# Layer 0's state sums moved from three steps back to two, small pieces placed anew, and the start of the experts loaded in another order

## The edit

TensorE's list in a step now ends with the sum of chunk m - 2, where it was m - 3. The small pieces of all engines are placed at other steps, some moved from behind to ahead of the main operation. In the tail, the first expert's W1 is loaded, split and awaited in two halves, the store of the last normed rows waits until W1 is in, and the two loads of z (2 MB) are issued behind the biases b1 and b2. 

Of the small pieces, these of TensorE and GpSimd feed one another (the step of 32, and whether the piece stands before or beside the main operation); j1 is layer 1's model of the same sequence:

| piece | before the change | after it |
|---|---|---|
| TensorE d_times_u, tile 1 | 3 beside | 4 before |
| TensorE d_times_u, tile 2 | 12 before | 11 beside |
| TensorE d_times_u, tile 3 | 20 before | 20 before |
| TensorE d_times_u, next tile 0 | 29 before | 27 before |
| TensorE in_proj(j1), tiles 0 to 3 | 2, 3, 4, 4 beside | 1 beside, 3 beside, 4 before, 4 beside |
| GpSimd make_q0, tile 1 | 1 beside | 3 before |
| GpSimd make_q0, tile 2 | 11 beside | 14 beside |
| GpSimd make_q0, tile 3 | 20 before | 21 before |
| GpSimd make_q0, next tile 0 | 26 beside | 27 beside |
| GpSimd add_x, tiles 0, 1, 2 | 14, 31, 31 beside | 10 beside, 20 before, 31 beside |

The diff is cut; the pieces of ScalarE, VectorE and the queue, which change place too, are left out of it.

```diff
--- before.py
+++ after.py
...
+    W1_PARTS = 2
+    CR_W1 = W1_PARTS
...
             sp.wait_ge(w2_lo, w + CR_ONE)
-            sp.dma_start(stage, d["w1"][bass.ds(e, 1), :, k * FG:k * FG + FG].rearrange("o (k p) f -> p (o k) f", p=P)).then_inc(w1_in, 16)
+            parts, rows = (1, DM) if w else (W1_PARTS, DM // W1_PARTS)
+            for h in range(parts):
+                sp.dma_start(stage[:, rows // P * h:rows // P * (h + 1)], d["w1"][bass.ds(e, 1), rows * h:rows * h + rows, k * FG:k * FG + FG].rearrange("o (k p) f -> p (o k) f", p=P)).then_inc(w1_in if h == parts - 1 else w1_first, 16)
...
         up_weights(sp.value_load(d["sel"][0:1, 0:1], min_val=0, max_val=E - 1), 0, 0)
+
+        sp.wait_ge(w1_in, 16)
         store_xT(NB - 1)
...
         end_phase(sp, 1)
-        sp.wait_ge(x_out, 32)
-        for b in range(HB):
-            sp.dma_start(x_sb[:, HTILES + TT * b:HTILES + TT * b + TT, :], d["z"][b].rearrange("t p d -> p t d")).then_inc(x_back, 16)
...
                 sp.dma_start(b1s[:, :], d["b1"][bass.ds(e, 1)].rearrange("o p f -> p (o f)")).then_inc(b1_in, 16)
                 sp.dma_start(b2b[:, i], d["b2"][bass.ds(e, 1)].to_broadcast([P, DM])).then_inc(b2_in, 16)
+                if j == 0:
+                    sp.wait_ge(x_out, 32)
+                    for b in range(HB):
+                        sp.dma_start(x_sb[:, HTILES + TT * b:HTILES + TT * b + TT, :], d["z"][b].rearrange("t p d -> p t d")).then_inc(x_back, 16)
...
              before(b, s)
-            if m >= 3:
-                sum_states(m - 3)
+            if m >= 2:
+                sum_states(m - 2)
             beside(b, s)
-        for m in range(STEPS - 3, STEPS):
+        for m in range(STEPS - 2, STEPS):
             sum_states(m)
...
 -        pe.wait_ge(w1_in, 16)
+        pe.wait_ge(w1_first, 16)
         warm(bank[0], WARM_LOAD)
...
-                    pe.wait_ge(w1_lo, w + 1 + CR_ONE)
+                    pe.wait_ge(w1_lo, w + 1 + CR_W1 if w else 1 + CR_ONE)
...
                             for kd in range(KD):
+                                if w == 0 and n == 0 and kd == KD // W1_PARTS:
+                                    pe.wait_ge(w1_lo, W1_PARTS + CR_ONE)
                                 last = mm3(bank[n % 2][:, :], [w1g[:, a, kd, f * P:f * P + P] for a in range(2)],
...
-        split_hi(w1_in, 16, w1g[:, 0], stage, up_done, CR_UP, w1_hi)
+        for h in range(W1_PARTS):
+            part = slice(KD // W1_PARTS * h, KD // W1_PARTS * (h + 1))
+            split_hi(w1_in if h == W1_PARTS - 1 else w1_first, 16, w1g[:, 0, part], stage[:, part], up_done, CR_UP, w1_hi)
...
-        lo_weights(w1_hi, 1, w1g, w1_lo)
+        for h in range(W1_PARTS):
+            lo_weights(w1_hi, h + 1, w1g, w1_lo, slice(KD // W1_PARTS * h, KD // W1_PARTS * (h + 1)))
```

More of the change, by code:

```diff
@@ L249, in build @@
     b2_used = sem("b2_used")
+    w1_first = sem("w1_first")
     w1_hi, w1_lo, w2_hi, w2_lo = sem("w1_hi"), sem("w1_lo"), sem("w2_hi"), sem("w2_lo")
@@ L436, in _ @@
             more = b + 1 < NB
+            load_dtw(j1)
             next_had(8 * b)
             if more:
+                load_ctx(b + 1)
                 load_inw(j0)
             next_had(8 * b + 1)
[L441 to L448, removed]
             if 1 <= b <= 2:
                 store_x(b - 1)
+            store_bc1(b)
+            if more:
+                load_xpw(j0)
+            next_had(8 * b + 2)
+            store_d1(b, 0)
+            next_had(8 * b + 3)
             if more:
                 load_dtw(j0)
-            store_u1(b)
             next_had(8 * b + 4)
@@ L457, in _ @@
                 store_c(b + 1)
+                load_b(b + 1, 2)
                 load_c(b + 1, 0)
-                load_b(b + 1, 2)
+            next_had(8 * b + 5)
             if 1 <= b <= 2:
@@ L462, in _ @@
             if more:
+                load_c(b + 1, 1)
                 load_b(b + 1, 5)
-                load_c(b + 1, 1)
-            next_had(8 * b + 5)
+            store_u1(b)
+            next_had(8 * b + 6)
             if more:
                 load_c(b + 1, 2)
-            next_had(8 * b + 6)
+            if b:
+                store_xT(b - 1)
             if more:
@@ L789, in before @@
             more = b + 1 < NB
-            if s == 1:
-                dt_proj(2 * b, 3)
+            if s == 0:
+                dt_proj(2 * b, 2)
+            if s == 3:
+                hadamard(8 * b + 0)
+            if s == 4:
+                in_proj(j1, 2)
+                d_times_u(ET * b + 1)
+            if s == 5:
+                turn_z(b, 0)
             if s == 6:
                 hadamard(8 * b + 1)
+                turn_z(b, 1)
             if s == 8:
-                turn_z(b, 1)
                 turn_z(b, 2)
             if s == 9:
-                turn_q(b, 3)
-            if s == 10:
-                turn_z(b, 3)
+                turn_q(b, 2)
             if s == 12:
-                d_times_u(ET * b + 2)
+                hadamard(8 * b + 2)
+            if s == 13:
                 dt_proj(j1, 0)
[L804 to L850, removed]
                 dt_proj(j1, 1)
@@ L858, in beside @@
             if s == 17:
+                hadamard(8 * b + 3)
+            if s == 18:
+                if more:
+                    in_proj(j0, 3)
+            if s == 19:
+                dt_proj(j1, 2)
+            if s == 20:
+                d_times_u(ET * b + 3)
+            if s == 21:
+                hadamard(8 * b + 4)
+            if s == 23:
+                if b:
+                    logits(b - 1, 0)
+                if more:
+                    x_proj(j0, 0)
+                    x_proj(j0, 1)
+            if s == 26:
+                if more:
+                    dt_proj(j0, 1)
+                hadamard(8 * b + 5)
+            if s == 27:
+                if more:
+                    d_times_u(ET * b + 4)
+            if s == 28:
+                if b:
+                    logits(b - 1, 1)
+            if s == 30:
+                if more:
+                    turn_q(b + 1, 1)
+            if s == 31:
+                if b:
+                    logits(b - 1, 3)
+        def beside(b, s):
+            j1, j0 = 2 * b + 1, 2 * b + 2
+            more = b + 1 < NB
+            if s == 0:
+                dt_proj(2 * b, 3)
+            if s == 1:
+                in_proj(j1, 0)
+            if s == 3:
+                in_proj(j1, 1)
+            if s == 4:
+                in_proj(j1, 3)
+            if s == 9:
+                turn_q(b, 3)
+            if s == 10:
+                turn_z(b, 3)
+            if s == 11:
+                d_times_u(ET * b + 2)
+                x_proj(j1, 0)
+            if s == 12:
+                x_proj(j1, 1)
+            if s == 17:
                 if more:
@@ L861, in beside @@
             if s == 18:
-                if more:
-                    in_proj(j0, 3)
                 if b:
                     turn_x(b - 1, 0)
[L866 to L869, removed]
+            if s == 20:
+                dt_proj(j1, 3)
+            if s == 23:
                 if more:
                     turn_b(b + 1)
-                    dt_proj(j0, 0)
             if s == 25:
                 if more:
-                    dt_proj(j0, 1)
+                    dt_proj(j0, 0)
             if s == 26:
-                hadamard(8 * b + 5)
-            if s == 27:
+                if b:
+                    turn_x(b - 1, 1)
+            if s == 28:
                 if b:
                     turn_x(b - 1, 2)
-                    logits(b - 1, 1)
             if s == 29:
@@ L1045, in up @@
                 if w == 0:
-                    pe.wait_ge(w1_lo, NB * NG + 1 + CR_ONE)
+                    pe.wait_ge(w1_lo, NB * NG + 1 + CR_W1)
                 else:
@@ L1319, in before @@
                     std_of(stats0, b + 1, rstdz, mvz, std0)
+            if s == 6:
+                silu_z(b, 0)
             if s == 7:
                 hadamard_hi(8 * b + 1)
-            if s == 8:
-                silu_z(b, 1)
+            if s == 9:
                 silu_z(b, 2)
-            if s == 18:
-                if b:
[L1327 to L1335, removed]
+                silu_u(j1)
+            if s == 14:
+                soft_out(j1, 0)
+                if more:
+                    tap0(j0, 0)
+            if s == 15:
+                if more:
+                    tap0(j0, 1)
+            if s == 22:
+                soft_in(j1, 1)
+            if s == 23:
+                hadamard_hi(8 * b + 4)
+            if s == 24:
+                if b:
+                    norm_x(b - 1, 1)
+            if s == 26:
                 if more:
-                    copy_xd(j0)
+                    copy_bt(b + 1)
             if s == 27:
[L1339 to L1343, removed]
+                hadamard_hi(8 * b + 5)
             if s == 30:
@@ L1356, in beside @@
             if s == 1:
+                tap0(j1, 0)
+            if s == 2:
                 soft_out(2 * b, 1)
```

(156 more changed lines are left out.)

64 lines of the change are left out of this document (6 added, 58 removed).

## The computation

```python
x = x + tanh(g_xattn[0]) * ssm(ctx, layernorm(x), L0 weights)
x = x + tanh(g_ffn[0])   * experts(layernorm(x))        # top 2 of 8 experts
x = x + tanh(g_xattn[1]) * ssm(ctx, layernorm(x), L1 weights)
x = x + tanh(g_ffn[1])   * ffn(layernorm(x))            # silu(x W1) * (x W3), Hadamard, W2

def ssm(hidden, z, ...):         # 4 sequences, 512 steps, 512 channels, 16 states
    u = silu(causal_conv4(in_proj_w @ hidden) + conv_b)
    dt_lo, Bm, Cm = split(x_proj_w @ u)
    delta = softplus(dt_proj_w @ dt_lo + dt_proj_b)
    # for every step t: state = state * exp(delta_t * A) + (delta_t * u_t) * B_t
    #                   y_t = sum over states of state * C_t
    return swap((y + D * u) * silu(z))

def experts(x):
    logits = x @ gate_w.T
    sel = top_k(logits.sum(axis=0), 2);  rw = softmax(logits[:, sel])
    h = gelu(x @ w1[sel] + b1[sel]);  y = h @ w2[sel] + b2[sel]
    return sum_k rw_k * y_k
```

## The kernel as it stood

| what | value |
|---|---|
| median of three runs | 1935.22 us |
| profiled execution, its own time | 1939.21 us |
| its span | 1937.4 us |
| TensorE matmuls busy | 1827.0 us (94%) |
| VectorE busy | 1460.0 us (75%) |
| ScalarE busy | 1093.1 us (56%) |
| GpSimd busy | 878.2 us (45%) |
| mean granted TensorE clock | 0.971 |
| share of the chain that ended last: TensorE | 63% |

### Its profile

How to read it: one execution, slowest core, us unless ns; L and a number is a source line. 1 busy time by engine, 2 the same in 40 slices (tenths; PEclk the granted TensorE clock), 3 DMA queues, 4 the chain that set the end, 5 groups by cost and what they waited for, 6 DMA issues and landing times.

```text
span 1937.4 us, 25049 instructions
## 1 busy us (share of the span) xinstructions
PE 1827.0 (94%) x9834; PEld 1069.7 (55%) x9834; DVE 1460.0 (75%) x1367; ACT 1093.1 (56%) x1484; POOL 878.2 (45%) x423
## 2 busy tenths in 40 slices
PE   6898898899887899999999999999989999999999
PEld 4676676677676455555555555555544444444444
DVE  5888988988987799999999999999874434432332
ACT  6786797797684655555555565555762432222121
POOL 2688688688695255555554455555422000000000
PEclk9999999998998899999999999999999999999999
DMA  6125126126025611351144114311222021111101
GB/s 201 34 75 172 47 90 206 45 95 209 25 67 189 268 60 60 108 192 61 60 165 178 60 60 153 146 61 60 93 87 71 1 87 65 60 50 66 66 22 44
DMA packets 92215, 186.97 MB, mean 97 GB/s; under 512 B 11074, under 2 KB 27714, under 8 KB 88002
## 3 DMA queue, kind: packets, MB, share of 16 engines
q1 hardware_dynamic: 92098, 185.38, 27.8%
HBM read 153.37 MB, written 31.98 MB: 96 GB/s over the span
## 4 chain that ended last, share of the span: by engine, by line
PE 63%; ACT 2%; POOL 2%; DVE 2%; issue 1%; DMA 0%; SPq 0%; ACTq 0%; DVEq 0%; POOLq 0%
PE ps L955 58%; PE ps L974 4%; POOL sc L2296 2%; PE ps L662 0%; PE ps L999 0%; DVE bnst L2015 0%; PE ps L969 0%; DMA b1s<-in_b 0%; ACT pool L1511 0%; ACT pool L1563 0%; DVE pool L2170 0%; POOL pt L2306 0%; ACT pool L1494 0%; ACT L1613 0%; ACT L1494 0%
## 5 line engine op out<-in xcount | busy, mean ns | idle before, releaser
L955 PE MATMUL ps<-pool 128*128 128x512 f16 x3840 | 854.5, 380 | 6.4 <-ACT pool L1494 4.6
L955 PEld LDWEIGHTS ps<-pool 128*128 128x128 f16 x3840 | 376.0, 98 | 433.4 <-ACT pool L1494 5.8
L2410 POOL TENSOR_TENSOR sc<-sc,bc 128x1024 f32<-128x1024 f32 x128 | 302.8, 2366 | 398.9 <-DVE pool L2101 249.5
L1810 DVE TENSOR_TENSOR_SCAN sc<-sc,ps 128x1024 f32<-128x1024 f32 x128 | 290.8, 2279 | 64.9 <-PE ps L782 52.3
L2296 POOL TENSOR_TENSOR sc<-sc,bc 128x1024 f32<-128x1024 f32 x128 | 306.5, 2409 | 50.4 <-DVE sc L1810 29.4
L2005 DVE TENSOR_TENSOR_SCAN sc<-sc,ps 128x1024 f32<-128x1024 f32 x128 | 292.0, 2281 | 5.9 <-ACT sc L1486 1.8
L1486 ACT ACTIVATE sc<-pt,negA 128x511 f32<-128x511 f32 x256 | 164.0, 710 | 159.0 <-DVE sc L2005 152.6
L750 PE MATMUL ps<-bc,x_sb 128*128 128x128 f32 x1536 | 203.4, 289 | 18.7 <-DVE sc L1810 18.5
L750 PEld LDWEIGHTS ps<-bc,x_sb 128*128 128x128 f32 x1536 | 192.8, 203 | 48.0 <-DVE sc L1810 24.3
L1613 ACT ACTIVATE bc<-ps 128x512 f32<-128x512 f32 x64 | 38.2, 596 | 270.7 <-PE ps L955 270.7
L2170 DVE SCALAR_TENSOR_TENSOR pool<-ps,bc 128x512 f32<-128x512 f32 x64 | 44.2, 690 | 191.6 <-ACT bc L1613 191.6
(11 more groups left out here) (171 smaller groups left out, 2078.1 us busy)
## 6 DMA issues: line engine op xcount, KB each, us to landing
bc<-bc SPq DMA_DIRECT2D x32, 1024.0 KB, 10.3
pool<-in_w SPq DMA_DIRECT2D x32, 1024.0 KB, 5.4
bc<-bc SPq DMA_DIRECT2D x40, 512.0 KB, 5.9
pt<-prep SPq DMA_DIRECT2D x16, 512.0 KB, 6.3
pool<-in_W1T SPq DMA_DIRECT2D x8, 1024.0 KB, 8.0
bc<-in_W3T SPq DMA_DIRECT2D x8, 1024.0 KB, 10.1
pool<-w2h SPq DMA_DIRECT2D x16, 512.0 KB, 5.0
pool<-in_inw SPq DMA_DIRECT2D x8, 512.0 KB, 4.8
```

What stands on the lines that cost most here:

```text
L955: ins = mm(out, wt[a], tok[b], start=(first and m == 0), stop=(last_k and m == 2))
L1810: V.tensor_tensor_scan(flat(h0[:, m % NH]), flat(dA0[:, m % ND]), ps[:, o:o + 2 * L], 0.0, ALU.mult, ALU.add).then_inc(scan_done, 1)
L2410: ins = G.tensor_tensor(h, h, bc[:, 1, NS * c:NS * c + NS, :], ALU.mult)
```

## On the chip

New time over old: 1.0052, so slower.

The changed kernel takes 1946.14 us (median of 15 runs, 1943.61 to 1947.33) where the kernel before takes 1935.22 (15 runs, 1929.22 to 1945.79). The ratio is 1.0052, with a 95% interval of 1.0039 to 1.0066: slower by half a per cent, some 10 us, where 20 us less had been forecast.

The account below looks back on a forecast made before the run. The prediction took TensorE as the nearest limit of layer 0's loop, with in-order engines waiting for one another above it. From 1935 us it took 18 for the loop and 2 for the tail: 1915 us, range 1893 to 1936.

Parts of the forecast that it names:

- TensorE is the nearest limit, and its 59 us of idle time are the ceiling: Layer 0's scan loop: TensorE is busy 489 of 548 us, so the gain can be at most 59 us.
- The scan should wait for its input product alone: Layer 0's loop, VectorE: slots freed a step earlier should end the scan's 52.3 us of waits for sums.
- The price, less slack for GpSimd: Layer 0's loop: GpSimd's state 0.6 us late in a quarter of the steps, stalling TensorE 19 us; about 1936 us.
- Products for GpSimd come before, or the multiply after, what it waited for: Layer 0's loop, GpSimd: new placement addresses its 47.0 us of waits for eight products d_times_u; no separate gain given.
- a third of the idle time, 16 to 20 us, comes back: Layer 0's loop: of TensorE's 59 us idle, about 16 to 20 us expected back; 18 entered the sum.
- The bias asked for first should land about 3 us earlier, 2 us net: Tail: bias load, 6.27 us behind 2 MB of z, lands about 3 us earlier; later work and z leave 2 net.

## Review

### Why the prediction was wrong

The main cause of the loss is layer 0's loop. With the sum two steps back as the only change, TensorE's matmuls wait 57.2 us for GpSimd's states (0.6 before), and the kernel takes 1969.06 us, 33 more than the kernel before; the new placement of the small pieces wins back 24 of these, to 1945.35 us with the old tail. In three traces of the new loop it takes 559.0, 559.2 and 564.5 us, in three of the old one 553.0, 554.0 and 558.7, so 560.9 - 555.2 = 5.7 us more by the means (from the start of the first scan to that of the last). The granted clock of the whole loop does not tell them apart: it is 0.93 to 0.96 in the three traces of the new one and 0.94 to 0.95 in those of the old. By time, the new loop with the old tail is at 1.0037 of the kernel before (1.0021 to 1.0054), the new tail with the old loop at 1.0018 (0.9999 to 1.0036, so a tail that costs nothing is not quite excluded). Together that is 1.0055, and the whole change measured 1.0052. After the start of the last scan, 1.3 us more go by up to the choice of the experts (23.7 for 22.4; with the old tail, too, it is 23.5, so this belongs to the loop's part), and 3.1 us more from there to the steady work of the experts, their first unbroken block of 24 matmuls (39.9 for 36.8).

- **"TensorE is the nearest limit, and its 59 us of idle time are the ceiling": right as a ceiling, wrong as a store to draw a third from.** The stretch from 60 to 608 us is not quite the 128 steps: the first scan starts at 41.1 us and the last at 599.8, so a step takes 4.40 us and not 4.28, and TensorE's idle time between these two is 62.0 us. In the middle of a sequence TensorE is full: steps 8 to 15 of the second sequence had it busy 30.97 of 31.70 us before and 30.56 of 30.90 after, at a granted clock of 1.00 in both. The gain there is 0.8 us in eight steps. Of the 62.0 us idle, 30.6 lie in the first eight steps of the four sequences and 19.7 in the last eight, where projections, taps and the next norms pass through ScalarE and VectorE. That a slot which comes free earlier does not shorten those chains is a reading of the traces; no run took them apart.

- **"The scan should wait for its input product alone": it does, but that wait took the place of the other.** VectorE waited 52.3 us for sums; now it waits 36.1 us for input products, and TensorE's idle time from the first scan to the last grew from 62.0, 63.6 and 59.1 us in the three traces of the old loop to 70.0, 67.1 and 62.3 in those of the new one: 4.9 us more by the means. Step 24 of the first two sequences shows how: x_proj (3.63 us), a sum, and a turn that awaits a copy of ScalarE stood ahead of the input product, and the step grew from 6.5 and 6.4 to 8.9 and 8.7 us. With x_proj placed one step later, behind the input product, step 24 fell to 2.7 us in both, but steps 24 to 27 together only from 18.4 to 17.8 and from 19.8 to 17.9: the next steps grew, and the kernel took 1944.3 us (ratio 1.0052 again).

- **The price, less slack for GpSimd, was named as the way to the other side, and it is real, but it was sized at 19 us.** Alone, the shorter lag made TensorE's matmuls wait 57.2 us and cost 33 us of the kernel's time. With the new placement the same wait is 7.1 us (0.6 before): the placement pays most of this price, and not all. By steps of the four sequences (us, means of the three traces of each loop, from the starts of the scans; idle is TensorE's):

| steps | 0 to 7 | 8 to 15 | 16 to 23 | 24 to 31 |
|---|---|---|---|---|
| time, old loop | 161.2 | 126.2 | 124.6 | 143.1 |
| time, new loop | 157.8 | 123.1 | 127.2 | 152.8 |
| idle, old loop | 29.1 | 2.9 | 10.0 | 19.6 |
| idle, new loop | 26.5 | 1.4 | 15.7 | 22.9 |

  The first half of the sequences gains 6.6 us and the second loses 12.3. The last eight steps are 9.7 us longer, but 6.4 of these are TensorE at work: some 40 more matmul records fall into them (878 for 836), and some 25 fewer into the eight steps ahead of them (753 for 778), which did not become shorter by it. So the idle time that was added lies in steps 16 to 23 (5.7 us) and in the last eight (3.3).

- **"Products for GpSimd come before, or the multiply after, what it waited for": the wait did not shrink.** It was 47.0 us in eight places and is 50.4 us in four, the longest 13.7.

- **The step that failed in sum** is therefore that a third of the idle time, 16 to 20 us, comes back: the loop lost 5.7 us. Step 28 of the last sequence shows one way in which time is lost (timeline of the changed kernel: start us, us, engine line; L1839 is the gate, L1798 lo_x, VectorE's low part of the normed rows split in two, L1831 the scan, L1819 VectorE's own input product, L790 the sum, L730 the logits, L670 the turn, L1301 and L1304 ScalarE's copies of it):

```profile
588.28 0.73 DVE L1839 SCALAR_TENSOR_TENSOR pool<-ps,gates,pool 128x512 f32<-128x512 f32 x1
588.92 0.68 DVE L1798 TENSOR_TENSOR pool<-ps,pool 128x512 f16<-128x512 f32 x1
589.52 2.28 DVE L1831 TENSOR_TENSOR_SCAN sc<-sc,ps 128x1024 f32<-128x1024 f32 x1
590.24 1.97 PE L790 MATMUL ps<-ident,sc 128*128 128x128 f32 x8 [2.54 <-POOL sc L2318]
591.72 1.86 DVE L1819 TENSOR_TENSOR ps<-pool,bc 128x1024 f32<-128x1024 f32 x1
...
592.00 1.72 PE L730 MATMUL ps<-gwT,pool 128*128 128x8 f32 x8
...
593.57 1.95 PE L790 MATMUL ps<-ident,sc 128*128 128x128 f32 x8
...
595.31 1.06 PE L670 MATMUL ps<-ident,yt 128*128 128x128 f32 x4
...
596.41 0.60 ACT L1301 ACTIVATE pool<-ps 128x512 f16<-128x512 f32 x1 [2.54 <-PE ps L670]
596.90 0.59 ACT L1304 ACTIVATE pool<-ps 128x512 f32<-128x512 f32 x1
597.52 0.69 DVE L1798 TENSOR_TENSOR pool<-ps,pool 128x512 f16<-128x512 f32 x1 [3.60 <-ACT pool L1304]
598.13 2.28 DVE L1831 TENSOR_TENSOR_SCAN sc<-sc,ps 128x1024 f32<-128x1024 f32 x1
```

  The same steps in the kernel before (L1777 lo_x, L1810 the scan, L1798 VectorE's own input product, L782 the sum):

```profile
589.39 2.27 DVE L1810 TENSOR_TENSOR_SCAN sc<-sc,ps 128x1024 f32<-128x1024 f32 x1
...
591.58 1.76 DVE L1798 TENSOR_TENSOR ps<-pool,bc 128x1024 f32<-128x1024 f32 x1
...
593.33 0.68 DVE L1777 TENSOR_TENSOR pool<-ps,pool 128x512 f16<-128x512 f32 x1
593.61 1.04 PE L782 MATMUL ps<-ident,sc 128*128 128x128 f32 x8
593.93 2.27 DVE L1810 TENSOR_TENSOR_SCAN sc<-sc,ps 128x1024 f32<-128x1024 f32 x1
```

  TensorE waits 2.54 us for a state. The logits, the next sum and the turn behind it come late, so ScalarE's copies of the turn come late, and VectorE stands 3.60 us at lo_x with a scan behind it whose input, VectorE's own product, was made by 593.6. The step took 8.6 us for 4.5. The Trainium skill, page "PSUM — Partial Sum Buffer", section "Engine vs sequencer instructions", says that the queues of ScalarE, VectorE and GpSimd are strict FIFO and that matmuls start in program order; the trace agrees, with those 3.60 us. The wait is only part of it: behind it, from 590.2 to 596.1 us, the clock granted to TensorE is 0.50, the lower of its two levels (1.2 GHz), where it is 1.00 in this step before the change. The four groups of matmuls took 6.70 us, where like groups took 3.69 in the kernel before, so some 3.0 of the 4.1 us by which the step grew stand beside slower matmuls. The rows of these two stretches (stretch, us, busy time of TensorE's matmuls and weight loads, VectorE, ScalarE, GpSimd, then the granted clock, the DMA share and GB/s), first the changed kernel, then the kernel before:

```profile
590.20:596.10 5.90, 5.86 (x28) 5.86 (x29) 3.55 (x3) 2.04 (x3) 5.90 (x3) 0.50 0.82 272
```

```profile
589.40:593.90 4.50, 3.85 (x33) 3.52 (x33) 4.50 (x5) 3.45 (x6) 4.50 (x3) 1.00 0.23 62
```

  Step 28 is not the whole account either. In another trace of the new loop, that with the old tail, it took 6.0 us at a granted clock of 0.93, while the last eight steps of that sequence still took 26.8 us (27.1 in the changed kernel, 24.3 before). With the sums of the last eight steps put back to three steps it took 5.9 us, but in the first three sequences steps 27 and 30 became longer, and the kernel took 1954.17 us. In the trace of the new placement with all sums three steps back, the last eight steps of the third sequence took 44.9 us (39.7 to 40.0 in the old loop) and those of the last 24.1 (24.3). So in these traces the two differ: the long lag brings the last sequence's end back, and the third's stays long with it. It is shown that lag and placement make the loss together and that it lies in the second half of the sequences; which single piece would cure it stays open. Putting the chain of the last norms back was not tried.

- **"The bias asked for first should land about 3 us earlier, 2 us net": no gain, and by the traces a loss.** The step overlooked a line of the diff: the queue waits for the whole of W1 before it reaches the barrier at the end of the phase. All engines stand at that barrier, which opens when both halves of W1 have landed, so the halves bring little: TensorE's first expert matmul starts 12.8 us after the choice of the experts, where it started after 13.2. The bias goes out 10.9 us after the choice, where it went out after 10.8, and z after 11.8 for 6.6. VectorE, which awaits z, starts 5.9 us later from the choice (22.9 for 16.9), and TensorE's steady work 3.1 us later (39.9 for 36.8). With that one wait removed the first expert matmul starts after 10.9 us and the bias goes out after 8.2, 2.6 us earlier than before, near the 3 us forecast. Yet VectorE still starts 3.7 us later than before (20.6), steady work comes after 37.2 us, and the kernel took 1943.59 us: so it seems that z, asked for later, takes back what the bias wins. With the old loop the same removal took steady work from 40.3 to 39.3 us only and the time from 1940.25 to 1938.19 us, with intervals that overlap, so the size of this part stays rough.

- The range ended at 1936 us, and slower had a chance of 0.10. The forecast counted a wait that ends as time won, without asking what the engine would wait for next.

### What to carry to other kernels

Idle time that the profile puts down to one releaser is no gain until the next releaser is known: look, in the steps where the wait is longest, for the event that would end it if the first were gone. A shorter distance between producer and consumer takes slack from every engine that works through its list in order; try it alone, and then see where the new placement fails to repay it, step by step and not in the mean, with the work that moved between the steps told apart from the waits, and with the granted clock beside each stretch. In a tail, look for a wait in the queue ahead of a barrier: it holds all engines, even those whose data are there.

### What was not expected

The first scan began at 41.4, 44.0, 43.8, 43.4 and 40.8 us in five traces that share the code up to there, so 3 us can arise ahead of the loop, and the new loop took 564.5 us in the trace where the clock granted in it was 0.93, 559.0 and 559.2 us at 0.95 and 0.96. The kernel before varied by 16.6 us over its 15 runs, the changed one by 3.7, and with the old tail put back by 7.8 over ten. One trace of each kernel would have put the loop's loss at 0.5 us (559.2 against 558.7).
